# Attention step with two rings of three banks and adjoining 32-column products

### What is the reference?

```python
def _L0_xattn_ref(q, k, v, w_q, b_q, w_k, b_k, w_v, b_v, w_o, b_o):   # 16 heads of 32
    ...
    qh = proj(q, w_q, b_q)
    kh = proj(k, w_k, b_k)
    vh = proj(v, w_v, b_v)
    scores = jnp.einsum('bhsd,bhtd->bhst', qh, kh) / np.sqrt(D_K)
    attn = jax.nn.softmax(scores, axis=-1)
    out = jnp.einsum('bhst,bhtd->bhsd', attn, vh)
    out = out.transpose(0, 2, 1, 3).reshape(B, S, N_HEADS * D_K)
    return out @ w_o.T + b_o
...
x = x + jnp.tanh(g_xattn[0]) * _L0_xattn_ref(_layernorm(x, axis=-1), ctx_1024, ctx_1024, ...)
x = x + jnp.tanh(g_ffn[0]) * _L0_ffn_ref(_layernorm(x, axis=-1), L0_ffn_w1, L0_ffn_b1, L0_ffn_w2, L0_ffn_b2)
```

### What does the change do?

The score tiles (`att_st`) and the tiles for the maxima (`att_sm`) each get a ring of three banks, instead of two double banks and two single ones. In a step one of each kind alternates, four times; then the value products and the ones products follow without a full-width product between them. At a turn two tiles for the maxima stand at the end of the step, after the ones products. The exponentials are taken on 512 columns, each with its own wait. The denominators are no longer copied by ScalarE and inverted in eight pieces: VectorE transposes them in 32x32 blocks from PSUM, takes one reciprocal of 16 columns (the 32 rows of a head hold the same denominators), and transposes them back from a broadcast operand. The projections have three accumulator banks instead of four.

```diff
@@ -94,6 +94,16 @@
 ONES_LAG = 4
 N2 = NT // 2
 QK_LOADS = 3 * (SB + 1)
+RING = 3
+SCORES = GH * KT
+
+
+def back(i):
+
+
+    return RING if i >= RING else i + 1 + (SCORES - 1 - i) % RING
+
+
 def place(h):
@@ -118,7 +128,7 @@
         self.mneg = m.sb("mneg", [P, GH * QT])
         self.m_hi = m.sb("m_hi", [GH * QT, P], F32R)
         self.m_lo = m.sb("m_lo", [GH * QT, P], F32R)
-        self.sm_ps = [m.ps(f"sm{i}") for i in range(2)]
+        self.sm_ps = [m.ps(f"sm{i}") for i in range(RING)]
         self.qk_in = [m.sem(f"qk_in{g}") for g in range(GROUPS)]
         self.v_in_sem = [m.sem(f"v_in{g}") for g in range(GROUPS)]
...
@@ -175,22 +186,22 @@
         st, th = divmod(r, SB)
         if i == 0 and half == 0:
             pe.wait_ge(self.qk_in[g], QK_LOADS * DMA * (b + 1 + h // HALVES))
-        if i == 1 and not (isinstance(b, int) and HALVES * b + h == 0):
+        if i % RING == RING - 1 and i < RING and not (isinstance(b, int) and HALVES * b + h == 0):
             pe.wait_ge(self.m_lo_done, HALVES * b + h)
-        if not (isinstance(b, int) and BTILES * b + n < 2):
-            pe.wait_ge(self.sm_read, BTILES * b + n - 1)
-        nc.tensor.matmul(self.sm_ps[n % 2][:], self.qs[g][0:STACK, half, j, st * P:(st + 1) * P],
+        if not (isinstance(b, int) and BTILES * b + n < RING):
+            pe.wait_ge(self.sm_read, BTILES * b + n - back(i) + 1)
+        nc.tensor.matmul(self.sm_ps[i % RING][:], self.qs[g][0:STACK, half, j, st * P:(st + 1) * P],
                          self.ks[g][0:STACK, j, th * NT:(th + 1) * NT], start=True, stop=True).then_inc(self.sm_done, 1)
     def turn_maxima(self, pe, b, h):
         pe.wait_ge(self.mneg_done, HALVES * b + h + 1)
-        self.nc.tensor.transpose(self.sm_ps[1][0:GH * QT, 0:P], self.mneg[:], self.ident[:]).then_inc(self.mT_done, 1)
+        self.nc.tensor.transpose(self.sm_ps[RING - 1][0:GH * QT, 0:P], self.mneg[:], self.ident[:]).then_inc(self.mT_done, 1)
     def maxima(self, dve, b, n):
         nc = self.nc
         h, i = divmod(n, MTILES)
         dve.wait_ge(self.sm_done, BTILES * b + n + 1)
-        nc.vector.tensor_reduce(self.mx2[h % 2][:, i // SB, i % SB:i % SB + 1], self.sm_ps[n % 2][:],
+        nc.vector.tensor_reduce(self.mx2[h % 2][:, i // SB, i % SB:i % SB + 1], self.sm_ps[i % RING][:],
                                 AX_X, ALU.max).then_inc(self.sm_read, 1)
         if i == MTILES - 1:
             dve.wait_ge(self.sm_read, BTILES * b + n + 1)
@@ -200,16 +211,16 @@
         nc = self.nc
         n = HALVES * b + h + 1
         dve.wait_ge(self.mT_done, n)
-        nc.vector.tensor_copy(self.m_hi[:], self.sm_ps[1][0:GH * QT, 0:P]).then_inc(self.m_hi_done, 1)
+        nc.vector.tensor_copy(self.m_hi[:], self.sm_ps[RING - 1][0:GH * QT, 0:P]).then_inc(self.m_hi_done, 1)
         dve.wait_ge(self.m_hi_done, n)
-        nc.vector.tensor_tensor(self.m_lo[:], self.sm_ps[1][0:GH * QT, 0:P], self.m_hi[:].bitcast(F32),
+        nc.vector.tensor_tensor(self.m_lo[:], self.sm_ps[RING - 1][0:GH * QT, 0:P], self.m_hi[:].bitcast(F32),
                                 ALU.subtract).then_inc(self.m_lo_done, 1)
 PCH = NT
 PNCH = TOK // PCH
 PTILES = 12
-PBANKS = 4
+PBANKS = 3
 STORES = DMA * (5 * PNCH + 3 + 2 * KD)
...
@@ -567,8 +577,9 @@
         qs, ks, vg, ones = lead.qs, lead.ks, lead.vg, lead.ones
         o_raw = [m.sb(f"o_raw{i}", [P, NT]) for i in range(2)]
         den = [m.sb(f"den{i}", [P, NT]) for i in range(2)]
+        inv = m.sb("inv", [P, NT // DH, 1])
         o_fin = [m.sb(f"o_fin{i}", [P, NT]) for i in range(2)]
-        st_ps = [ctx.enter_context(nc.psum_tensor(f"att_st{i}", [P, 2, NT], F32)) for i in range(2)]
+        st_ps = [m.ps(f"st{i}") for i in range(RING)]
         o_ps = m.ps("o")
         den_ps = m.ps("den")
...
@@ -644,12 +656,13 @@
             def add_pair(b, q):
                 pool.wait_ge(ones_done, PAIRS * b + q + 1)
-                pool.wait_ge(exp_done, 2 * BSTEPS * b + 4 * q + 6)
+                pool.wait_ge(exp_done, GH * (BSTEPS * b + 2 * q + 2))
                 slot = 2 * q % PS
                 nc.gpsimd.tensor_tensor(psum[q % 2][:], probs[:, slot], probs[:, slot + 1], ALU.add).then_inc(sum_done, 1)
             def normalise(b, h):
                 pool.wait_ge(o_stored[h % 2], DMA * (GROUPS * b + h // 2 + 1))
+                pool.wait_ge(o_read, HALVES * b + h + 2)
                 pool.wait_ge(inv_done, HALVES * b + h + 1)
                 nc.gpsimd.tensor_tensor(o_fin[h % 2][:], o_raw[h % 2][:], den[h % 2][:], ALU.mult).then_inc(o_done, 1)
@@ -676,31 +689,25 @@
         @block.scalar
         def _(act):
             def exps(b, s):
-                for p in range(2):
-                    act.wait_ge(st_done, 2 * BSTEPS * b + 2 * s + p + 1)
-                    if p == 0:
+                for j in range(GH):
+                    act.wait_ge(st_done, GH * (BSTEPS * b + s) + j + 1)
+                    if j == 0:
                         act.wait_ge(pv_done, BSTEPS * b + s + 1)
                         act.wait_ge(sum_done, PAIRS * b + s // 2 + 1)
-                    nc.scalar.activation(probs[:, s % PS, 2 * p:2 * p + 2], st_ps[p][:], ACT.Exp,
+                    nc.scalar.activation(probs[:, s % PS, j], st_ps[(GH * s + j) % SCORES % RING][:], ACT.Exp,
                                          scale=SCALE).then_inc(exp_done, 1)
             def read_numerator(b, h):
                 act.wait_ge(pv_done, BSTEPS * b + KT * (h + 1) + PS)
                 act.wait_ge(o_done, HALVES * b + h + 1)
                 nc.scalar.copy(o_raw[h % 2][:], o_ps[:]).then_inc(o_read, 1)
-
-            def read_denominator(b, h):
-                act.wait_ge(ones_done, PAIRS * b + KT // 2 * (h + 1) + 2)
-                nc.scalar.copy(den[h % 2][:], den_ps[:]).then_inc(den_read, 1)
             def step(b, s):
                 if exists(b, s, BSTEPS):
                     exps(b, s)
                 if s >= KT and s % KT == 0:
                     read_numerator(b, s // KT - 1)
-                if s >= KT and s % KT == ONES_LAG - 1:
-                    read_denominator(b, s // KT - 1)
             for s in range(4):
                 step(0, s)
@@ -712,24 +719,31 @@
         @block.vector
         def _(dve):
-            E8 = NT // KT
-
-            def invert(b, h, e):
-
-                if e == 0:
-                    dve.wait_ge(den_read, HALVES * b + h + 2)
-                ins = nc.vector.reciprocal(den[h % 2][:, e * E8:(e + 1) * E8], den[h % 2][:, e * E8:(e + 1) * E8])
-                if e == KT - 1:
-                    ins.then_inc(inv_done, 1)
+            def spread(b, h):
+                dve.wait_ge(ones_done, PAIRS * b + KT // 2 * (h + 1) + 2)
+                dve.wait_ge(o_done, HALVES * b + h + 1)
+                nc.vector.transpose(den[h % 2][:], den_ps[:]).then_inc(den_read, 1)
+
+            def invert(b, h):
+                dve.wait_ge(den_read, HALVES * b + h + 2)
+                dve.wait_ge(inv_done, HALVES * b + h)
+                nc.vector.reciprocal(inv[:], den[h % 2][:].rearrange("p (c w) -> p c w", w=DH)[:, :, 0:1]).then_inc(inv_short, 1)
+
+            def gather(b, h):
+                dve.wait_ge(inv_short, HALVES * b + h + 1)
+                nc.vector.transpose(den[h % 2][:].rearrange("p (c w) -> p c w", w=DH),
+                                    inv[:].broadcast_to([P, NT // DH, DH])).then_inc(inv_done, 1)
+
+            DIVIDE = {(0, 0): spread, (0, 2): invert, (1, 2): gather}
             BEFORE = KT + ONES_LAG
             def step(b, s):
                 turn = s % KT == KT - 2 and exists(b, s // KT + 1, HALVES)
                 for k in range(PER):
-                    if k == 1 and turn:
+                    if k == 2 and turn:
                         lead.split_maxima(dve, b, s // KT + 1)
-                    if k == turn and s >= BEFORE:
-                        invert(b, (s - BEFORE) // KT, (s - BEFORE) % KT)
+                    if s >= BEFORE and ((s - BEFORE) % KT, k) in DIVIDE:
+                        DIVIDE[(s - BEFORE) % KT, k](b, (s - BEFORE) // KT)
                     n = MTILES + AHEAD + PER * s + k
                     if exists(b, n, BTILES):
                         lead.maxima(dve, b, n)
@@ -744,27 +758,27 @@
         @block.tensor
         def _(pe):
-            def scores(b, s, p):
+            def scores(b, s, j):
                 h, kt = divmod(s, KT)
                 g, half = place(h)
-                if isinstance(b, int) and b == 0 and s < BSTEPS and s % (SB * KT) == 0 and p == 0:
+                i = GH * kt + j
+                first = isinstance(b, int) and b == 0
+                if first and s < BSTEPS and s % (SB * KT) == 0 and j == 0:
                     pe.wait_ge(rows_set, 2 + g)
-                if isinstance(b, int) and b == 0 and s == 0 and p == 1:
+                if first and s == 0 and j == 2:
                     pe.wait_ge(pj_free, over - 2)
-                if kt == 0 and p == 0:
+                if i == 0:
```

(34 more changed lines are left out.)

### What did one profiled run look like?

How to read it: one execution, slowest core, us unless ns; L and a number is a source line. 1 busy time by engine, 2 the same in 40 slices (tenths; PEclk the granted TensorE clock), 3 DMA queues, 4 the chain that set the end, 5 groups by cost and what they waited for, 6 DMA issues and landing times. The chain is left out here.

```text
span 2109.6 us, 31809 instructions
## 1 busy us (share of the span) xinstructions
PE 1998.9 (95%) x10594; PEld 1256.9 (60%) x10594; DVE 1666.4 (79%) x2723; ACT 884.6 (42%) x1142; POOL 969.9 (46%) x404
## 2 busy tenths in 40 slices
PE   7998999999999999999999999686999999999997
PEld 6887774444444444444444444465778778778775
DVE  6454656777867877678777774687899999999998
ACT  3222224555545555455555556354323323223322
POOL 1000005666656666566666667586333333333332
PEclk9999999999999999999999999898999999999999
DMA  6749349033213333123333000797101101101110
GB/s 244 259 160 288 123 150 228 16 81 76 52 42 76 81 81 76 28 64 78 81 81 76 11 12 16 257 341 256 38 1 61 60 2 58 60 18 42 60 40 22
DMA packets 117728, 200.29 MB, mean 95 GB/s; under 512 B 7632, under 2 KB 41424, under 8 KB 117584
## 3 DMA queue, kind: packets, MB, share of 16 engines
q1 hardware_dynamic: 117584, 198.48, 32.7%
HBM read 122.43 MB, written 75.50 MB: 94 GB/s over the span
## 5 line engine op out<-in xcount | busy, mean ns | idle before, releaser
L193 DVE TENSOR_REDUCE att_mx<-att_sm 128x1 f32<-128x512 f32 x1024 | 670.3, 675 | 204.9 <-PE att_sm L182 204.7
L649 POOL TENSOR_TENSOR att_psum<-att_probs 128x2048 f32<-128x2048 f32 x127 | 582.0, 4582 | 404.6 <-PE att_den L800 349.8
L685 ACT ACTIVATE att_probs<-att_st 128x1024 f32<-128x1024 f32 x512 | 496.8, 1021 | 426.6 <-PE att_st L759 364.0
L182 PE MATMUL att_sm<-att_ks,att_qs 96*128 96x512 f32 x1024 | 454.0, 450 | 17.8 <-DVE att_mx L193 17.5
L182 PEld LDWEIGHTS att_sm<-att_ks,att_qs 96*128 96x128 f32 x1024 | 190.4, 188 | 356.3 <-DVE att_mx L193 236.2
L1351 POOL TENSOR_TENSOR ffn_a<-ffn_a,ffn_v 128x512 f32<-128x512 f32 x128 | 214.2, 1673 | 408.9 <-DVE ffn_v L1372 408.9
L759 PE MATMUL att_st<-att_qs,att_ks 98*128 98x512 f32 x1024 | 324.2, 399 | 6.9 <-issue 4.9
L775 PE MATMUL att_o<-att_probs,att_vg 128*32 128x512 f32 x2048 | 275.8, 611 | 0.1
L1305 ACT ACTIVATE ffn_g<-ffn_v,ffn_lower_bias 128x512 f32<-128x512 f32 x128 | 92.8, 725 | 425.8 <-DVE ffn_v L1372 425.8
L759 PEld LDWEIGHTS att_st<-att_qs,att_ks 98*128 98x128 f32 x1024 | 194.6, 191 | 44.9 <-issue 11.1
L1525 PE MATMUL ffn_acc<-wf_hi,ffn_y 128*128 128x512 f32 x512 | 206.2, 403 | 11.2 <-DVE ffn_x_raw L1413 8.8
(11 more groups left out here) (133 smaller groups left out, 2566.2 us busy)
## 6 DMA issues: line engine op xcount, KB each, us to landing
att_qs<-q_hi SPq DMA_DIRECT2D x64, 256.0 KB, 9.2
att_ks<-k_hi SPq DMA_DIRECT2D x32, 512.0 KB, 9.3
prj_ct<-in_ctxT SPq DMA_DIRECT2D x8, 1024.0 KB, 9.5
prj_xt<-in_x SPq DMA_DIRECT2D x8, 1024.0 KB, 11.6
k_hi<-prj_kh SPq DMA_DIRECT2D x8, 1024.0 KB, 4.4
k_lo<-prj_kl SPq DMA_DIRECT2D x8, 1024.0 KB, 6.6
v<-prj_vt SPq DMA_DIRECT2D x8, 1024.0 KB, 4.4
att_qs<-q_lo SPq DMA_DIRECT2D x32, 256.0 KB, 8.0
```

The source lines that it names most:

```text
L182: nc.tensor.matmul(self.sm_ps[n % 2][:], self.qs[g][0:STACK, half, j, st * P:(st + 1) * P], self.ks[g][0:STACK, j, th * NT:(th + 1) * NT], ...
L193: nc.vector.tensor_reduce(self.mx2[h % 2][:, i // SB, i % SB:i % SB + 1], self.sm_ps[n % 2][:], AX_X, ALU.max).then_inc(self.sm_read, 1)
L649: nc.gpsimd.tensor_tensor(psum[q % 2][:], probs[:, slot], probs[:, slot + 1], ALU.add).then_inc(sum_done, 1)
L685: nc.scalar.activation(probs[:, s % PS, 2 * p:2 * p + 2], st_ps[p][:], ACT.Exp, scale=SCALE).then_inc(exp_done, 1)
```

### What were the times without the change?

| what | value |
|---|---|
| time, median of three | 2108.68 us |
| profiled execution, its own time | 2111.4 us |
| its span | 2109.6 us |
| TensorE (PE) busy | 95% of the span |
| VectorE (DVE) busy | 79% |
| GpSimd (POOL) busy | 46% |
| ScalarE (ACT) busy | 42% |
| 900 to 1200 us (attention): PE, DVE, ACT, POOL busy of 300 us | 300.0, 239.1, 162.0, 191.2 us |
| its granted TensorE clock | 1.00 |
| exponential of 1024 columns, L685 | x512, 1021 ns each |
| addition of two steps, L649 | x127, 4582 ns each |
| reciprocal of 64 columns, L721 | x256, 538 ns each |

### Faster or slower?

Change in run time: -1.6%.

The changed kernel takes 2076.69 us (median of four runs, 2072.39 to 2083.61), the kernel before 2110.41 us beside it (2107.67 to 2113.49): a ratio of 0.9839, 95% interval 0.9821 to 0.9857, or 33.7 us less. The forecast was 2052 us, 58 us less than the kernel before beside it. The profiled execution took 2078.24 us, with a span of 2076.1 us.

What follows compares the result with a forecast made beforehand. TensorE was taken to bound the attention stage. A step of 3.83 us becomes about 3.58 us, 64 us saved over 256 steps, less about 8 us taken back: 2052 us predicted, range 2022 to 2088 us.

Steps and rivals of the forecast that it cites:

- the burst of four tiles: Attention step: four maxima come in one 1.9 us burst; with three banks the fourth tile waits only for the first's maximum.
- The term of a plain step: Attention on TensorE: a step falls from 3.83 to about 3.58 us; over 256 steps, 0.25 x 256 = 64 us saved.
- the moved tile: Full-width tile between the two narrow products: in the alternating run it costs 0.23 instead of 0.43 us, 0.20 us saved.
- the changeover between the narrow products: TensorE, attention step: the two narrow products adjoin, so the changeover between them goes; estimated 0.05 us more saved.
- from this I take back about 8 us: Deduction of about 8 us from the saving, for turns of the maxima and the projection's three accumulator banks instead of four.
- The lighter VectorE: VectorE's division: 4.3 us of reciprocals per query block become two transposes and a short reciprocal, estimated under 2 us.
- The strongest way to a slower kernel: TensorE waits at the ring, 0.3 us or more a step beyond the saving, and projection stalls on its third bank: about 2150 us.

### Why was the prediction right in direction and too large in size?

**The main cause.** The change takes 33.7 us off (2110.41 to 2076.69 us) because the two kinds of 32-column products now stand side by side. With one full-width tile put back between them and the rest of the change kept, the kernel took 2156.69 us, 80 us more; of the 0.50 us by which a plain step grew, about a third is another wait that this order brings, of the fourth score tile for an exponential, and 0.35 us is left where that wait is short. In the trace a full-width tile between two narrow groups costs TensorE 0.43 us, in a run of its kind 0.23 us, and the changeover behind the value products falls from 1.00 to 0.88 us: 0.32 us in each plain step, 3.83 to 3.51 us. The Trainium skill, "TensorEngine Tiling (Array Packing)", section Key Properties, says that a change of the tiling mode drains TensorE; the trace agrees, with 0.43 us against 0.23 us for the same tile. The two kinds of products differ in their type as well (fp32r for the full-width ones, fp32 for the narrow ones), and no run tells the one from the other as the reason for the changeover.

**The rings of three banks are what makes the order pay.** The forecast said that with three banks the burst of four tiles would not wait for VectorE. In plain steps it does not: the eight tiles start 0.23 to 0.24 us apart after the first. With the order alone, in the kernel before with its two banks, the kernel took 2178.68 us; the third tile waited for a maximum and came 0.78 us after the second. That kernel had the old division too, but the division is not the reason: in the changed kernel with only the old division put back, plain steps stayed at 3.50 us and the kernel took 2099.96 us.

**The term of a plain step was mis-sized, too small.** The forecast had 0.20 us for the moved tile and 0.05 us, an estimate, for the changeover between the narrow products. The first held; the second was 0.12 us, and a plain step saved 0.32 to 0.33 us, not 0.25. Over the attention that is 81 us in place of 64. The total came out 25 us off and not some 40 because this error and the one below go opposite ways; in that there is luck.

**The step that failed is "from this I take back about 8 us".** It lumped together the turns of the maxima and the lost bank of the projections, without a duration for either, and left the other irregular steps out. All that it stands for took back some 47 us of the 81. Measured:

- The turns. The turn and the step behind it took 7.82 us before and 8.00 us after, while two plain steps fell from 7.66 to 7.00 us. So a turn loses 0.84 us against the plain saving (0.69 us in the last blocks); the 30 turns with such a pair lose 24 us. At the turn two tiles stand behind the narrow products; VectorE waits 1.64 us for them, has six maxima to take in a row, and TensorE waits for its banks in the next step. The timeline of the changed kernel there (PEld is TensorE's weight load, which stands ahead of each product):

```profile
1024.84 0.97 PE L193 MATMUL att_sm<-att_ks,att_qs 96*128 96x512 f32 x3
1025.37 3.68 DVE L204 TENSOR_REDUCE att_mx<-att_sm 128x1 f32<-128x512 f32 x6 [1.64 <-PE att_sm L193]
...
1026.12 0.19 PEld L193 LDWEIGHTS att_sm<-att_ks,att_qs 96*128 96x128 f32 x1 [0.52 <-DVE att_mx L204]
...
1026.71 0.19 PEld L193 LDWEIGHTS att_sm<-att_ks,att_qs 96*128 96x128 f32 x1 [0.30 <-DVE att_mx L204]
...
1027.31 0.19 PEld L193 LDWEIGHTS att_sm<-att_ks,att_qs 96*128 96x128 f32 x1 [0.30 <-DVE att_mx L204]
```

  With TensorE's transpose of the maxima left out (it holds TensorE for 0.03 us) and all tiles kept in the run, the pair took 7.00 us and the kernel 2059.55 us. Moving just one of the two tiles ahead, between the narrow products, changed nothing (2074.96 us): what VectorE gains, TensorE pays in changeovers.
- The bank. Four accumulators had covered the wait of the key tiles for the stores of the chunk before; three don't. In the kernel before, three banks instead of four cost 18 us by themselves (2128.52 us), and in the changed kernel the attention's first score tile comes 14 us later. Its first value products come 16 us later.
- The last block, which the forecast did not mention. There are no tiles for the maxima between the score tiles any more, and the fourth waits for an exponential (0.66 us before its load, by the timeline below): 3.04 us a step instead of 2.55, 4 us over the last nine steps.

```profile
1262.15 0.96 PE L775 MATMUL att_st<-att_qs,att_ks 98*128 98x512 f32 x3
...
1263.33 0.19 PEld L775 LDWEIGHTS att_st<-att_qs,att_ks 98*128 98x128 f32 x1 [0.66 <-ACT att_probs L698]
```

Together: 0.33 us in some 245 steps would be 81 us; less 24 for the turns, 16 for the later start, 4 for the last steps, and about 5 for the steps with VectorE's transposes, the first block and longer returns of the loop, that leaves 32 us; what follows the attention is 2 us shorter, and 33.7 us were measured.

**The lighter VectorE is worth more than was said.** The forecast listed the cheaper division as slack only. With the old division put back into the changed kernel it took 2099.96 us, 23 us more: plain steps stayed at 3.50 us, but the turn and its neighbour went from 8.00 to 8.40 us and the step with the first reciprocal from 3.58 to 4.00 us. VectorE has slack on average and not at the turn. In the step with the first reciprocal it is not its load: VectorE stood still for 1.22 us until ScalarE had copied the denominators, and TensorE then waited for a maximum.

**The strongest way to a slower kernel**, TensorE waiting at the ring in every step, did not come about in this order of the work; it did with two banks kept (2178.68 us), and in part with one tile put back between the narrow products (2156.69 us).

### What carries over to other kernels?

Group the products of one tiling on TensorE: each changeover here cost 0.1 to 0.2 us, and a single full-width tile between two narrow groups pays on both sides. Such an order makes bursts for the engines that read the results, so give it enough PSUM banks, and ask what the stage that lends them was using them for. When a saving is multiplied by the number of steps, price the irregular steps (the turn, the first, the last) by their own rows: here the turns alone took 24 of 81 us.

### What did the runs show that was not expected?

- A cast of 16x128 values between two SBUF tiles on VectorE took 3.18 us while GpSimd added two SBUF tiles, and ended 0.08 us after that addition (453.44 + 3.18 against 451.96 + 4.58 us); from PSUM the same cast took 0.27 us beside the same addition. The Trainium skill, "SBUF — State Buffer", section Who interferes with whom, says that a copy or cast in a two-port mode and a GpSimd operation take a shared port pair as an exclusive lock, so that the later one is fully blocked; the trace agrees, with 3.18 against 0.27 us.
- The returns of the attention's loop cost a stall of several us on TensorE: the two blocks around the first return took 36.61 + 30.63 us, against 2 x 29.08 elsewhere, 9.1 us more; in the kernel before it was 35.13 + 34.40 against 2 x 30.80, 7.9 us more. In the changed kernel TensorE stood still for 4.86 us at the first return, and then ran at a granted clock of 0.51 from 593 to 600 us (the level of 1.2 GHz), with 0.43 us from one full-width tile to the next instead of 0.23. What ended the standstill the trace does not show ("issue"), and no run tried its cause.

```profile
593.89 0.79 PE L193 MATMUL att_sm<-att_ks,att_qs 96*128 96x512 f32 x1 [4.86 <-issue]
594.48 0.63 PE L775 MATMUL att_st<-att_qs,att_ks 98*128 98x512 f32 x1
594.91 0.63 PE L193 MATMUL att_sm<-att_ks,att_qs 96*128 96x512 f32 x1
```

- VectorE's maxima follow each other without a gap when their tiles wait: four took 2.48 us (from 1000.86 us), 0.62 us each, though the page of the profile has a mean of 680 ns for one.
